# Non-local layer: all four value tiles in full precision, two side by side in output halves

## The chip, the core and the metric

The kernel runs on one core of one Trainium2 chip. A core has a matrix engine (PE, with its weight loads listed apart as PEld), three engines for elementwise work (DVE, ACT, POOL), a queue engine that starts DMAs (SP), a main on-chip memory, and eight accumulator banks that PE writes and DVE and ACT read. The engines run on their own programs and meet at semaphores. The metric is the device time of one execution, in microseconds.

## The reference

Four images of 128 channels and 64x64 = 4096 positions pass through two layers. The first is an attention layer with a group normalisation; the change does not touch it. The second is a non-local layer, on `x` as the first left it:

```python
theta = jnp.einsum('oc,bcn->bon', theta_w, xf) + theta_b[:, None]
phi   = jnp.einsum('oc,bcn->bon', phi_w, xf) + phi_b[:, None]
g     = jnp.einsum('oc,bcn->bon', g_w, xf) + g_b[:, None]
scores = jnp.einsum('bci,bcj->bij', theta, phi)
attention = jax.nn.softmax(scores, axis=-1)
out = jnp.einsum('bci,bij->bcj', g, attention)
out = jnp.einsum('oc,bcn->bon', W_w, out) + W_b[:, None]
return x + out.reshape(b, c, h, w)
```

theta, phi and g have 64 channels. The softmax runs over j, and the product with g sums over i: row i of the exponentials is scaled by one number, the reciprocal of its sum, and that number can go into g instead. All of it is float32.

## The kernel before, in words

For each image the first layer runs in eight groups of 512 rows, then the second layer in eight groups of 512 rows i. A group of the second layer has 16 score tiles: four quarters q of 1024 columns j, and in each four tiles t of 128 rows.

A score tile (`scores_1`, line 478, written S in the order strings) is four matmuls of 512 columns into one of two `score_slot` tiles of two banks each. DVE takes the row maximum (`maximum_1`, M), ACT writes the exponentials and their sums into the tile `work` (`exp_1`, E), and that gives the slot back. The two slots take turns strictly. The projection for theta (T, quarter 1) and that for the rows of g (G, quarter 3) each take one turn of a slot too.

The value product (`pv` in `iteration_1`, line 536, written P) works on the exponentials of the group before, so PE has scores of one group and values of another in one loop. Each quarter has its own sum of two banks, `bank_pair0` or `bank_pair1`, which DVE adds to `acc` in memory (`add_sum`, A). The four tiles of a quarter go two ways:

- Tiles 0 and 1 ("whole"): POOL multiplies 64 rows of g by the softmax weights into the left half of a 128-column operand whose right half is zero (`gwh`), and PE multiplies it with the float32 exponentials as they are, in two matmuls (line 545).
- Tiles 2 and 3 ("split"): ACT copies the exponentials as a high part (`hi`, line 743, H), DVE subtracts it for a low part (`lo`, line 945, L), POOL splits the weighted g likewise into 64 + 64 columns, and PE runs four matmuls in the short float32 format, high and low part by two halves of 512 (line 555).

Rows 0 to 63 and 64 to 127 of `acc` are added by the output projection, whose weight holds W twice.

The work has no scheduler. `PE_ORDER`, `ACT_ORDER` and `DVE_ORDER` (lines 56 to 64) give each engine its order by quarter, and each waits at a semaphore for what it needs. The softmax weights of a group are made at the end of its fourth quarter, for tiles 0 and 1 first: offsets (D0) after M1, factors on ACT, row sums (R0) and weights (W0) on DVE, and then the products of g on POOL. An exponential of the new group overwrites `work` only when the value product of that quarter and tile has been made, or the low part has been taken. A group of the second layer has P in a pass more than S: the first pass has no P, seven passes in a loop have both, and the last has P only, with the output projection, the statistics of the next image and the final sum between.

Of the kernel before, what the change touches and what calls it, by code (L numbers as in the profile page):

```python
# [17 lines left out]
F32 = mybir.dt.float32  # L18
# [5 lines left out]
P = 128  # L24
# [23 lines left out]
WHOLE = (0, 1)  # L48
SPLIT = (2, 3)
HALVES = (slice(0, 2), slice(2, 4))  # L50
NW, NS = len(WHOLE), len(SPLIT)
HL_RING = 4
# [10 lines left out]
DVE_ORDER = ("M0 L2 M1 L3 M2 M3".split(), "L2 T0 M0 L3 M1 A0 M2 M3".split(), "L2 M0 L3 M1 A1 M2 M3".split(),  # L63
             "L2 G0 M0 L3 M1 D0 M2 A2 R0 M3 W0 D1 A3 R1 W1".split())


# [72 lines left out]
def build(nc, x, out, w):  # L139
    with ExitStack() as ctx:  # L140
# [23 lines left out]
        hlh = [r[:, 2 * L + i * 2 * QW:2 * L + i * 2 * QW + QW] for i in range(HL_RING)]  # L164
        hll = [r[:, 2 * L + i * 2 * QW + QW:2 * L + (i + 1) * 2 * QW] for i in range(HL_RING)]
        ghl = [r[:, o + i * N:o + (i + 1) * N].rearrange("p (t c) -> p t c", t=NT) for i in range(2)]
# [12 lines left out]
        gtmp = sb("g_weighted", [P, NS * CI])  # L179
        gwh = [sb(f"g_whole{i}", [P, NW, P]) for i in range(2)]  # L180
# [66 lines left out]
        s_max1, s_hi1, s_lo1 = sem("max1"), sem("p1_hi"), sem("p1_lo")  # L247
# [3 lines left out]
        s_gw, s_gt, s_gh, s_g = sem("g_whole_ready"), sem("g_weighted"), sem("g_hi"), sem("g_ready")  # L251
        s_masks, s_pick = sem("masks_ready"), sem("picks_ready")
        s_pvs = [sem(f"pv1_split{i}") for i in range(HL_RING)]
        s_pvf = sem("pv1_whole")
# [84 lines left out]
        def _(sp):  # L339
            for s in (*s_free, *s_lo, *s_oev, *s_pv, *s_t, *s_pvs, *s_acc, s_pr, s_h1, s_h2):  # L340
                sp.sem_inc(s, CREDIT)
# [14 lines left out]
            def end_of_batch(b, following):  # L356

                sp.wait_ge(s_pvs[NS - 1], b * (NG * NQ * NS // HL_RING) + (NG - 1) * (NQ * NS // HL_RING) + 1 + CREDIT)
                load(following)
                store(b)  # L360
# [13 lines left out]
        def _(pe):  # L374
# [131 lines left out]
            def iteration_1(b, g, has_pv, has_scores):  # L506
# [29 lines left out]
                def pv(n):  # L536
                    q, t = n // NT, n % NT
                    a = pair[q % 2]
                    if t == 0:
                        pe.wait_ge(s_acc[q % 2], gi(2, CREDIT + q // 2))  # L540
                    if t in WHOLE:
                        i = WHOLE.index(t)
                        pe.wait_ge(s_gw, gi(NQ * NW, q * NW + i + 1))
                        for c in range(2):
                            ins = mm(a[:, c * N:(c + 1) * N], gwh[q % 2][:, i, :],  # L545
                                     f[:, q, t, c * N:(c + 1) * N], start=(t == 0), stop=False)
                        ins.then_inc(s_pvf, 1)
                    else:
                        i = SPLIT.index(t)
                        m = q * NS + i  # L550
                        pe.wait_ge(s_g, gi(NQ * NS, m + 1))
                        pe.wait_ge(s_lo1, gi(NQ * NS, m + 1))
                        for part in (hlh, hll):
                            for c in range(2):
                                ins = mm(a[:, c * N:(c + 1) * N], ghl[q % 2][:, i, :],  # L555
                                         part[m % HL_RING][:, c * N:(c + 1) * N],
                                         start=False, stop=(t == NT - 1 and part is hll))
                        ins.then_inc(s_pvs[m % HL_RING], 1)

                for q in range(1 if first_run else 0, NQ):  # L560
# [3 lines left out]
                    for what in PE_ORDER[q]:  # L564
                        if what == "P" and has_pv:
                            pv(q * NT + np_)
                            np_ += 1
# [7 lines left out]
                        if not has_scores and q == NQ - 1 and what == "P" and np_ == 2:  # L575
                            group_mean(b + 1, slot[U_STATS % 2], Uses(pe, b))
# [73 lines left out]
        def _(act):  # L650
# [79 lines left out]
            def iteration_1(b, g, has_pv, has_scores):  # L730
# [4 lines left out]
                def hi(n):  # L735

                    q, t = n // NT, n % NT
                    if q == NQ:
                        home = score_home(uses, b, t, first_run)
                        act.wait_ge(home.s_free, home.given_up)  # L740
                    m = q * NS + SPLIT.index(t)
                    act.wait_ge(s_pvs[m % HL_RING], gi(NQ * NS // HL_RING, CREDIT + m // HL_RING))
                    act.activation(hlh[m % HL_RING], f[:, q % NQ, t, :], ACT.Copy).then_inc(s_hi1, 1)  # L743

# [7 lines left out]
                def exp1(n):  # L752
# [3 lines left out]
                    if has_pv and t in WHOLE:  # L756
                        act.wait_ge(s_pvf, gi(NQ * NW, q * NW + WHOLE.index(t) + 1))
                    elif has_pv:
                        act.wait_ge(s_lo1, gi(NQ * NS, q * NS + SPLIT.index(t) + 1))
# [6 lines left out]
                for q in range(1 if first_run else 0, NQ):  # L766
                    if first_run and q == NQ - 2:
                        phi_hi(b, NQ - 1)
                    for what in ACT_ORDER[q]:
                        kind, i = what[0], int(what[1])  # L770
                        if kind == "H" and (has_pv if q * NT + i < NQ * NT else has_scores):
                            hi(q * NT + i)
# [48 lines left out]
        def _(dve):  # L821
# [105 lines left out]
            def iteration_1(b, g, has_pv, has_scores):  # L927
# [6 lines left out]
                def add_sum(q):  # L934
                    m = q * NS + NS - 1
# [320 lines left out]
```

## Time and profile before

| | |
|---|---|
| median of 3 runs | 3542.41 us (3541.6 to 3542.53) |
| profiled execution, its span | 3543.4 us |
| PE busy, share of the span | 3384.2 us, 96% |
| DVE busy | 2703.9 us, 76% |
| ACT busy | 2258.3 us, 64% |
| POOL busy | 873.8 us, 25% |

The profiled execution and its span are the same thing here, since the span runs from the first instruction to the last. In the rows below L545 is line 545 of the kernel before. A matmul's length in a row has its modelled end in it, so the pace of a stream is read from the distance of two starts. A float32 matmul of the program stands as two records, each with its own weight load; one in the short format stands as one.

### The profile page before, as it was taken

Reading aid. Unit: us, or ns where it says so; the run is one execution under the profiler, and the core shown is the slowest. Engines: PE = TensorE matmul, PEld = TensorE weight load, DVE = VectorE, ACT = ScalarE, POOL = GpSimd, SP = SyncE. Lnnn points to the kernel's source line nnn. Section 1 sums busy time; section 2 is a strip of 40 time slices with the busy share of each in tenths; the row PEclk is TensorE's granted clock in tenths of the full one; section 3 lists DMA queues with packets and bytes.
Section 4 is the critical chain, followed back from the end, with each engine's and each line's share of the span. In section 5 each row is a group of like instructions: output and inputs, shape, how many; then the busy total and the mean of one; then the engine's idle time right before and its main releaser. Section 6 shows DMA issues by size and latency. Waiting matters only on the chain.

```text
span 3543.4 us, 49211 instructions
## 1 busy us (share of the span) xinstructions
PE 3384.2 (96%) x15368; PEld 2459.7 (69%) x15368; DVE 2703.9 (76%) x3409; ACT 2258.3 (64%) x3785; POOL 873.8 (25%) x1365
## 2 busy tenths in 40 slices
PE   6999999999899999999989999999998999998998
PEld 5878785555678887556568878756556788875665
DVE  6767767888677767888867667779886677668888
ACT  4666666666466666666546666666655666666664
POOL 1121213333111121333302112233330212124333
PEclk9999999999999999999999999999999999999999
DMA  1000000000100000000010000000001000000001
GB/s 54 0 0 0 0 1 1 0 0 23 49 0 0 0 0 1 1 0 0 30 43 0 0 0 0 1 1 0 0 36 37 0 0 0 0 1 1 0 0 48
DMA packets 8634, 28.83 MB, mean 8 GB/s; under 512 B 2786, under 2 KB 3426, under 8 KB 8034
## 3 DMA queue, kind: packets, MB, share of 16 engines
q1 hardware_dynamic: 7296, 27.53, 2.1%
q8 instruction: 42, 0.69, 0.1%
q14 instruction: 46, 0.38, 0.0%
q10 hardware_dynamic: 1250, 0.23, 0.0%
HBM read 19.37 MB, written 8.39 MB: 8 GB/s over the span
## 4 chain that ended last, share of the span: by engine, by line
PE 78%; DVE 11%; issue 7%; ACT 3%; POOL 1%; DVEq 0%; SPq 0%; ACTq 0%; DMA 0%; POOLq 0%
PE score_slot L394 20%; PE bank_pair L413 13%; PE bank_pair L545 8%; PE score_slot L485 7%; PE bank_pair L423 7%; PE bank_pair L425 7%; PE bank_pair L424 7%; DVE st L873 5%; PE bank_pair L555 3%; DVE acc L938 2%; DVE operands_r L945 1%; PE score_slot L441 1%; ACT work L666 1%; PE score_slot L589 1%; PE score_slot L524 1%
## 5 line engine op out<-in xcount | busy, mean ns | idle before, releaser
L882 DVE TENSOR_TENSOR operands_r<-bank_pair,operands_r 128x512 fp32r<-128x512 f32 x1024 | 706.8, 691 | 542.9 <-ACT operands_r L676 539.2
L676 ACT ACTIVATE operands_r<-bank_pair 128x512 fp32r<-128x512 f32 x1024 | 612.2, 598 | 601.9 <-PE bank_pair L413 595.5
L394 PE MATMUL score_slot<-operands_r 128*128 128x512 f32 x3072 | 841.3, 409 | 9.8 <-ACT work L655 9.2
L666 ACT ACTIVATE work<-score_slot,st 128x1024 f32<-128x1024 f32 x488 | 544.4, 1115 | 407.4 <-DVE st L873 399.3
L485 PE MATMUL score_slot<-operands_r 128*128 128x512 f32 x1952 | 621.9, 441 | 42.0 <-ACT work L666 33.9
L873 DVE TENSOR_REDUCE st<-score_slot 128x1 f32<-128x1024 f32 x488 | 596.1, 1221 | 82.3 <-PE score_slot L485 73.3
L413 PE MATMUL bank_pair<-ident,work 128*128 128x128 f32 x4096 | 616.5, 273 | 2.2
L912 DVE TENSOR_REDUCE st<-score_slot 128x1 f32<-128x1024 f32 x496 | 606.0, 1222 | 14.0 <-PE score_slot L394 7.2
L394 PEld LDWEIGHTS score_slot<-operands_r 128*128 128x128 f32 x3072 | 540.7, 189 | 108.7 <-ACT work L655 10.0
L413 PEld LDWEIGHTS bank_pair<-ident,work 128*128 128x128 f32 x4096 | 504.6, 140 | 155.9 <-DVE operands_r L882 30.1
L655 ACT ACTIVATE work<-score_slot,st 128x1024 f32<-128x1024 f32 x512 | 569.3, 1112 | 32.9 <-DVE st L912 23.8
L485 PEld LDWEIGHTS score_slot<-operands_r 128*128 128x128 f32 x1952 | 353.5, 189 | 245.3 <-ACT work L666 99.8
L545 PE MATMUL bank_pair<-work,g_whole 128*128 128x512 f32 x1024 | 485.1, 599 | 33.0 <-POOL g_whole L1176 33.0
L423 PE MATMUL bank_pair<-operands_r 128*128 128x512 f32 x1024 | 463.6, 453 | 0.0
L425 PE MATMUL bank_pair<-operands_r 128*128 128x512 f32 x1024 | 403.5, 394 | 0.0
L424 PE MATMUL bank_pair<-operands_r 128*128 128x512 f32 x1024 | 400.2, 391 | 0.0
L1143 POOL TENSOR_TENSOR weights_spread<-weights_transposed,pick_tile 64x512 fp32r<-64x512 f32 x32 | 33.0, 1033 | 1461.9 <-DVE weights_transposed L891 1461.9
L945 DVE TENSOR_TENSOR operands_r<-work,operands_r 128x1024 fp32r<-128x1024 f32 x256 | 337.9, 1326 | 1.3
L545 PEld LDWEIGHTS bank_pair<-work,g_whole 128*128 128x128 f32 x1024 | 192.6, 190 | 200.8 <-issue 136.3
L555 PE MATMUL bank_pair<-operands_r 128*128 128x512 f32 x1024 | 280.9, 403 | 10.2 <-POOL operands_r L1186 10.2
L743 ACT ACTIVATE operands_r<-work 128x1024 fp32r<-128x1024 f32 x256 | 263.8, 1047 | 32.1 <-PE bank_pair L555 32.1
L555 PEld LDWEIGHTS bank_pair<-operands_r 128*128 128x128 f32 x1024 | 188.8, 189 | 81.9 <-issue 28.4
(145 smaller groups left out, 2992.6 us busy)
## 6 DMA issues: line engine op xcount, KB each, us to landing
work<-in_x SPq DMA_DIRECT2D x20, 512.0 KB, 5.8
x_residual<-in_x SPq DMA_DIRECT2D x4, 2048.0 KB, 7.8
out<-x_residual SPq DMA_DIRECT2D x16, 512.0 KB, 3.4
wk_sb<-wk_t ACTq DMA_DIRECT2D x1, 64.0 KB
wo_sb<-wo_t ACTq DMA_DIRECT2D x1, 64.0 KB
wq_sb<-wq_t SPq DMA_DIRECT2D x1, 64.0 KB
wv_sb<-wv SPq DMA_DIRECT2D x1, 64.0 KB
wth_sb<-theta_w_t ACTq DMA_DIRECT2D x1, 32.0 KB
```

Of the source, the lines that this page charges most:

```text
L394: ins = mm(s[:, c * N:(c + 1) * N], a[:, t * P:(t + 1) * P], kk[:, q * QW + c * N:q * QW + (c + 1) * N], start=first, stop=last)
L413: ins = pe.transpose(t_bank[n % 2][:, t * P:(t + 1) * P], p0[(n // MT) % 2][:, t, (n % MT) * P:(n % MT + 1) * P], ident[:, :])
L423: mm(ob, vh[:, c], pth[n % PT_RING], start=(j == 0), stop=False)
L424: mm(ob, vl[:, c], pth[n % PT_RING], start=False, stop=False)
L425: mm(ob, vh[:, c], ptl[n % PT_RING], start=False, stop=(j == MT - 1)).then_inc(s_pv[n % PT_RING], 1)
L485: ins = mm(home.bank[:, c * N:(c + 1) * N], th[:, t * P:(t + 1) * P], ph[:, q * QW + c * N:q * QW + (c + 1) * N], start=first, stop=not first)
L545: ins = mm(a[:, c * N:(c + 1) * N], gwh[q % 2][:, i, :], f[:, q, t, c * N:(c + 1) * N], start=(t == 0), stop=False)
L666: act.activation(f[:, q, t, :], home.bank[:, :], ACT.Exp, bias=nm1[:, q, t:t + 1], accum_out=z1[:, q, t:t + 1]).then_inc(home.s_free, 1)
L676: act.activation(pth[n % PT_RING], t_bank[n % 2], ACT.Copy).then_inc(s_hi, 1)
L873: dve.tensor_reduce(nm1[:, q, t:t + 1], home.bank[:, :], AXX, ALU.max, negate=True).then_inc(s_max1, 1)
L882: dve.tensor_tensor(ptl[n % PT_RING], t_bank[n % 2], pth[n % PT_RING].bitcast(F32), ALU.subtract).then_inc(s_lo[n % 2], 1)
L912: dve.tensor_reduce(dst, slot[u % 2][:, :], AXX, ALU.max, negate=True).then_inc(s_max, 1)
```

## The change

All four tiles of a quarter go the "whole" way, and two at a time. POOL makes one 64-column operand for each tile (`gw`). PE takes tiles 0 and 1 as one block, then tiles 2 and 3 as another: in each, for each half of 512 columns, the first tile goes into rows 0 to 63 of the sum and the second into rows 64 to 127. The copies H, the subtractions L and the split of g are gone, with their semaphores. The exponentials of two tiles wait for their block. A quarter is now P S S P S S on PE, where P is such a block.

```diff
-PE_ORDER = ("SPSPPSSP", "PTSPSPPSS", "PSPSPSPS", "PGSPSSPSP")
+TILES = ((0, 1), (2, 3))
+PE_ORDER = ("PSSPSS", "PTSSPSS", "PSSPSS", "PGSSPSS")
-ACT_ORDER = ("H2 H3 E0 E1 H6 E2 E3".split(), "H3 T0 E0 E1 H6 E2 E3".split(), "H3 E0 E1 H6 E2 E3".split(),
-             "H3 E0 E1 D0 E2 E3 D1".split())
+ACT_ORDER = ("E0 E1 E2 E3".split(), "T0 E0 E1 E2 E3".split(), "E0 E1 E2 E3".split(), "E0 D0 E1 E2 E3 D1".split())
...
-             "L2 G0 M0 L3 M1 D0 M2 A2 R0 M3 W0 D1 A3 R1 W1".split())
+DVE_ORDER = ("M0 M1 M2 M3 A0".split(), "T0 M0 M1 M2 M3 A1".split(), "M0 M1 M2 M3 A2".split(),
+             "G0 M0 M1 D0 M2 R0 W0 M3 D1 A3 R1 W1".split())
...
-                        for c in range(2):
-                            ins = mm(a[:, c * N:(c + 1) * N], gwh[q % 2][:, i, :],
-                                     f[:, q, t, c * N:(c + 1) * N], start=(t == 0), stop=False)
-                        ins.then_inc(s_pvf, 1)
-                    else:
...
+                    pe.wait_ge(s_gw[half], gi(NQ, q + 1))
+                    for c in range(2):
+                        for i, t in enumerate(TILES[half]):
+                            ins = mm(a[i * CI:(i + 1) * CI, c * N:(c + 1) * N], gw[q % 2][:, t, :],
+                                     f[:, q, t, c * N:(c + 1) * N], start=(half == 0), stop=(half == 1))
+                    ins.then_inc(s_pv1[half], 1)
...
+                    if has_pv:
+                        act.wait_ge(s_pv1[t // 2], gi(NQ, q + 1))
...
+                def weighted_rows(q, half):
+                    if q == 0:
+                        pool.wait_ge(s_w1[half], gi(1, 1))
+                    for t in TILES[half]:
+                        ins = pool.tensor_tensor(gw[q % 2][:, t, :], rows[:, t, :],
+                                                 wgt1[:, q, t:t + 1].broadcast_to([P, CI]), ALU.mult)
+                    ins.then_inc(s_gw[half], 1)
```

PE's program at the start of the loop, quarter 0, before (L485 is a score tile, L545 a whole value tile, L555 a split one):

```order
L485 MATMUL score_slot1<-operands_r 128x512 x4
L540 ISA
L543 ISA
L545 MATMUL bank_pair0<-work,g_whole0 128x512 x2
L514 REGISTER_ALU
L482 REGISTER_ALU
L485 MATMUL score_slot0<-operands_r 128x512 x4
L543 REGISTER_ALU
L545 MATMUL bank_pair0<-work,g_whole0 128x512 x2
L555 MATMUL bank_pair0<-operands_r 128x512 x4
L514 REGISTER_ALU
L485 MATMUL score_slot1<-operands_r 128x512 x4
```

The same place after the change (L474 is a score tile, L533 a block of two value tiles; 64x512 is the output of one matmul):

```order
L533 MATMUL bank_pair0<-work,g_weighted0 64x512 x4
L471 ISA
L474 MATMUL score_slot1<-operands_r 128x512 x4
L503 REGISTER_ALU
L471 REGISTER_ALU
L474 MATMUL score_slot0<-operands_r 128x512 x4
L533 MATMUL bank_pair0<-work,g_weighted0 64x512 x4
L503 REGISTER_ALU
L474 MATMUL score_slot1<-operands_r 128x512 x4
L503 REGISTER_ALU
L471 REGISTER_ALU
L474 MATMUL score_slot0<-operands_r 128x512 x4
```

A value block now opens the loop, where a score tile stood, and eight value matmuls of 64 output rows replace four of 128 rows and eight in the short format in each quarter.

DVE's program at the end of the loop, quarter 3, before (L873 is a maximum, L967 and L970 the offsets D, L938 an add A, L979 and L981 the row sums R, L988 and L990 the weights W):

```order
L970 TENSOR_TENSOR st1<-st1 128x4x2
L873 TENSOR_REDUCE st1<-score_slot1 128x1
L936 REGISTER_ALU
L938 TENSOR_TENSOR acc<-bank_pair0,acc 128x1024
L977 REGISTER_ALU
L979 TENSOR_TENSOR st1<-st1 128x4x2
L981 TENSOR_REDUCE st1<-st1 128x2
L873 TENSOR_REDUCE st1<-score_slot0 128x1
L988 RECIPROCAL st1<-st1 128x2
L990 TENSOR_TENSOR st1<-st1 128x4x2
```

And after (L836 is a maximum, L926 ends D0, L935 and L937 are R0, L944 and L946 W0):

```order
L926 TENSOR_TENSOR st1<-st1 128x4x2
L836 TENSOR_REDUCE st1<-score_slot1 128x1
L933 REGISTER_ALU
L935 TENSOR_TENSOR st1<-st1 128x4x2
L937 TENSOR_REDUCE st1<-st1 128x2
L944 RECIPROCAL st1<-st1 128x2
L946 TENSOR_TENSOR st1<-st1 128x4x2
L836 TENSOR_REDUCE st1<-score_slot0 128x1
```

The first weights now stand ahead of the last maximum, and the add of quarter 2 has gone from between.

## Rows read from the trace of the kernel before

**Rows 1.** Stretches of one image; busy us (instructions) by engine, clock, DMA share, GB/s.

```profile
568.92:609.08 40.16, 36.98 (x127) 24.04 (x128) 34.75 (x41) 29.18 (x47) 14.29 (x37) 0.96 0.00 1
...
774.40:815.79 41.39, 39.53 (x139) 24.81 (x138) 37.04 (x43) 27.73 (x44) 14.45 (x37) 1.00 0.00 0
...
857.17:868.53 11.36, 9.05 (x38) 5.89 (x36) 9.97 (x17) 6.37 (x11) 2.21 (x6) 1.00 0.00 0
868.53:906.92 38.39, 31.02 (x85) 16.18 (x85) 29.68 (x40) 11.47 (x15) 14.44 (x31) 0.95 0.29 107
```

**Rows 2.** Chain of waits in one group, in order: start, us, what.

```profile
683.60 1.72 PE bank_pair L545 x4
685.32 0.92 PE score_slot L485 x4
686.24 0.93 PE bank_pair L555 x4
```

**Rows 3.** DVE by line, 650.51 to 815.79: busy us, mean ns, idle before.

```profile
L945 DVE TENSOR_TENSOR operands_r<-work,operands_r 128x1024 fp32r<-128x1024 f32 x33 | 43.9, 1330 | 0.1
```

**Rows 4.** Timeline around one score slot's turn: start, us, engine, line, [idle before].

```profile
678.49 1.11 ACT L666 ACTIVATE work<-score_slot,st 128x1024 f32<-128x1024 f32 x1 [1.19 <-DVE st L873]
...
679.75 1.21 PE L485 MATMUL score_slot<-operands_r 128*128 128x512 f32 x4 [0.28 <-ACT work L666]
...
681.00 1.23 DVE L873 TENSOR_REDUCE st<-score_slot 128x1 f32<-128x1024 f32 x1 [0.27 <-PE score_slot L485]
...
682.25 1.12 ACT L666 ACTIVATE work<-score_slot,st 128x1024 f32<-128x1024 f32 x1 [0.28 <-DVE st L873]
```

**Rows 5.** Timeline of PE around a 64-row matmul pair (L441) among whole-array ones.

```profile
549.19 0.39 PE L425 MATMUL bank_pair<-operands_r 128*128 128x512 f32 x1
549.51 0.73 PE L441 MATMUL score_slot<-weights_spread,pick_quarter 64*128 64x512 f32 x2
550.17 0.50 PE L423 MATMUL bank_pair<-operands_r 128*128 128x512 f32 x1
550.50 0.39 PE L424 MATMUL bank_pair<-operands_r 128*128 128x512 f32 x1
```

**Rows 6.** Timeline of PE's weight loads there, and in a whole value tile.

```profile
549.51 0.29 PEld L441 LDWEIGHTS score_slot<-weights_spread,pick_quarter 64*128 64x128 f32 x2 [0.35 <-issue]
...
653.42 0.19 PEld L545 LDWEIGHTS bank_pair<-work,g_whole 128*128 128x128 f32 x1 [0.24 <-issue]
```

**Rows 7.** Timeline of the projections T and G in the slots.

```profile
650.51 1.00 PE L532 MATMUL score_slot<-wg_sb,x_stage 128*128 128x64 f32 x8
...
672.11 1.02 PE L524 MATMUL score_slot<-x_residual,wth_sb 128*128 x2
...
673.25 0.69 ACT L750 ACTIVATE operands_r<-score_slot,vec 128x512 fp32r<-128x512 f32 x1 [0.16 <-PE score_slot L524]
...
673.97 0.76 DVE L824 SCALAR_TENSOR_TENSOR operands_r<-score_slot,vec,operands_r 64x512 fp32r<-64x512 f32 x1 [1.06 <-ACT operands_r L750]
```

**Rows 8.** Timeline of the softmax weights: row sums and weights, POOL's product, PE.

```profile
660.89 0.17 DVE L990 TENSOR_TENSOR st<-st 128x8 f32<-128x8 f32 x1
...
661.14 0.54 POOL L1176 TENSOR_TENSOR g_whole<-g_rows,st 128x64 f32<-128x64 f32 x2 [1.36 <-DVE st L990]
...
661.49 1.98 PE L545 MATMUL bank_pair<-work,g_whole 128*128 128x512 f32 x4 [0.47 <-POOL g_whole L1176]
...
662.51 0.15 DVE L979 TENSOR_TENSOR st<-st 128x8 f32<-128x8 f32 x1
...
663.10 0.17 DVE L990 TENSOR_TENSOR st<-st 128x8 f32<-128x8 f32 x1
```

**Rows 9.** Timeline of DVE at the loop's start and at the image's end.

```profile
578.72 0.17 DVE L990 TENSOR_TENSOR st<-st 128x8 f32<-128x8 f32 x1
...
886.96 4.84 DVE L1023 BATCH_NORM_STATS2 bst<-work 128x6 f32<-128x512 f32 x8
...
901.37 0.15 DVE L1042 RECIPROCAL gn<-gn 128x1 f32<-128x1 f32 x1
```

More of the change, by code:

```diff
@@ L178, in build @@
         gsb = sb("g_rows", [P, NT * CI])
-        gtmp = sb("g_weighted", [P, NS * CI])
-        gwh = [sb(f"g_whole{i}", [P, NW, P]) for i in range(2)]
+        gw = [sb(f"g_weighted{i}", [P, NT, CI]) for i in range(2)]
         ident, gmat, ones = sb("ident", [P, P]), sb("gmat", [P, P]), sb("ones", [P, P])
@@ L250, in build @@
             for n in ("nmin1", "diff1", "efac1", "ez1", "zsum1", "zrec1", "wgt1")]
-        s_gw, s_gt, s_gh, s_g = sem("g_whole_ready"), sem("g_weighted"), sem("g_hi"), sem("g_ready")
+        s_gw = [sem(f"g_weighted_{half}") for half in ("first", "second")]
         s_masks, s_pick = sem("masks_ready"), sem("picks_ready")
-        s_pvs = [sem(f"pv1_split{i}") for i in range(HL_RING)]
-        s_pvf = sem("pv1_whole")
+        s_pv1 = [sem(f"pv1_{half}") for half in ("first", "second")]
         s_acc = [sem(f"acc_added{i}") for i in range(2)]
@@ L534, in grows, with pv @@
                     ins.then_inc(s_full[u % 2], 1)
-                def pv(n):
-                    q, t = n // NT, n % NT
+                def pv(q, half):
                     a = pair[q % 2]
-                    if t == 0:
+                    if half == 0:
                         pe.wait_ge(s_acc[q % 2], gi(2, CREDIT + q // 2))
-                    if t in WHOLE:
-                        i = WHOLE.index(t)
-                        pe.wait_ge(s_gw, gi(NQ * NW, q * NW + i + 1))
-                        for c in range(2):
-                            ins = mm(a[:, c * N:(c + 1) * N], gwh[q % 2][:, i, :],
-                                     f[:, q, t, c * N:(c + 1) * N], start=(t == 0), stop=False)
-                        ins.then_inc(s_pvf, 1)
-                    else:
[L549 to L558, printed above, removed]
+                    pe.wait_ge(s_gw[half], gi(NQ, q + 1))
[4 more added lines that the diff above has]
+                    ins.then_inc(s_pv1[half], 1)
                 for q in range(1 if first_run else 0, NQ):
@@ L574, in iteration_1 @@
                             ns += 1
-                        if not has_scores and q == NQ - 1 and what == "P" and np_ == 2:
+                        if not has_scores and q == NQ - 1 and what == "P" and np_ == 1:
                             group_mean(b + 1, slot[U_STATS % 2], Uses(pe, b))
@@ L956, in g_rows @@
                     if has_pv:
-                        dve.wait_ge(s_g, gi(NQ * NS, NQ * NS))
+                        for half in range(2):
+                            dve.wait_ge(s_gw[half], gi(NQ, NQ))
                     dve.tensor_tensor(gsb[:, :].rearrange("p (t c) -> p t c", t=NT),
@@ L997, in iteration_1 @@
                         kind, i = what[0], q * NT + int(what[1])
-                        if kind == "L" and (has_pv if i < NQ * NT else has_scores):
-                            lo(i)
                         if kind == "M" and has_scores:
@@ L1002, in iteration_1 @@
                         if kind == "A" and has_pv:
+                            if not has_scores and int(what[1]) == NQ - 1:
+                                offset_moment(b + 1, slot[U_STATS % 2])
                             add_sum(int(what[1]))
@@ L1005, in iteration_1 @@
                                 final_sum(b, int(what[1]) - 1)
-                            if not has_scores and int(what[1]) == NQ - 2:
-                                offset_moment(b + 1, slot[U_STATS % 2])
                         if kind == "T" and has_scores:
@@ L1122, in _ @@
             pool.memset(zeros[:, :], 0.0)
-            for i in range(2):
-                pool.memset(gwh[i][:, :, :], 0.0)
             blocks = gmat[:, :].rearrange("p (a c) -> p a c", c=GROUP_CHANNELS)
```

60 lines of the change are left out of this document (7 added, 53 removed).

## The prediction, made before the changed kernel ran

> **What bounds the kernel now.** I cut one image at the G projections, which recur once in a group, and read the busy time between them [rows 1]. A group of the loop takes 41.39 us; PE is busy for 39.53 and DVE for 37.04 of them, ACT for 27.73. No engine is free enough to be forgotten, so I followed the chain of waits through a group. It goes along PE for most of the way: a whole value tile holds it 1.72 us, a score tile 0.92, a split value tile 0.93 [rows 2]. So four records of a float32 matmul go by in 1.72 us (0.43 each), four of the short format in 0.92 (0.23 each). Where the chain leaves PE it goes through DVE's maxima, subtractions and adds.
>
> The second limit is the score slot. From a score tile's start to its maximum are 1.25 us (679.75 to 681.00), from there to the exponential 1.25, from an exponential's start to the next score tile in the slot 1.26 (678.49 to 679.75) [rows 4]: 3.76 us for a turn, two slots, so two tiles in 3.76 us at best.
>
> **What goes.** DVE loses eight subtractions a group of 1.33 us [rows 3], 10.6 of its 37.04; ACT loses eight copies. DVE is left with about 26 us, less than the 35 that PE has below, so neither sets the pace, and the removed work is worth only what PE waited for it. POOL keeps four products a quarter, and has 27 us free [rows 1]. So the price is decided on PE, in the slots, and at the weights.
>
> **The value block.** Before, a quarter's values hold PE for 2 x 1.72 + 2 x 0.93 = 5.30 us [rows 2]. After, it is two blocks of four float32 matmuls, eight records each. One after the other they last 8 x 0.43 = 3.42 us (6.84 a quarter); if the two row halves of a sum run at one time, the least is four records, 1.71 us (3.42 a quarter). I take a value between. The two records of one matmul use the same half, so the second must follow the first; if instructions start in program order, the second tile's first record can start only beside the first tile's second. The block then goes first, both, both, both, last: five record times, 2.14 us. No row shows two halves at once; the bounds are 1.71 and 3.42.
>
> Each block also stands between tiles that use the whole array. The nearest row is the 64-row pair L441 [rows 5]: from 549.19 to 550.50 four matmuls start, which at 0.23 would take 0.92; they take 1.31. Going into a part of the array and back cost 0.39 us, and its weight load sat idle for 0.35 us first, where it could have run ahead [rows 6]. For 64 columns no row has a price; it lies between nothing and 0.39, and I take 0.39, the only switch in the trace. So a block X = 2.14 + 0.39 = 2.53 us, and a half quarter, P S S, H = 2.53 + 2 x 0.92 = 4.37 us. That is over the slots' 3.76: PE sets the pace.
>
> The Trainium skill ("TensorE: Matmul & The Clock Gate", Part 3, Measured speedup vs the span model) gives the span of tiles side by side as one matmul and about 4 ns for each further tile, measured also for three column tiles. By it the block would be four record times with nothing on top, 1.71 us; it does not say that this holds for the two records of a float32 matmul.
>
> **A group.** Eight half quarters, 8 x 4.37 = 34.96 us. T and G add their streams, 0.85 (two records of 0.43) and 1.00 us [rows 7]. T also holds its slot for 1.14 + 0.72 + 0.76, about 2.68 us, until DVE has read it [rows 7]; the second score tile after it takes that slot and would have come after 0.85 + 0.92, so it waits 0.91. G is read soon enough to cost only its stream.
>
> Then an added wait. The loop now opens with a block, which needs W0 and POOL's product; before, a score tile stood first and covered part of this. From the third score tile of quarter 3: 1.25 to its maximum, 1.22 for it, 0.59 to the weights' start (662.51 to 663.10), 0.25 to POOL, 0.54 for two products, 0.08 to PE [rows 4, 8]: 3.93 us, where the two score tiles that PE has left take 1.84. So 2.09 us in which PE waits, and everything behind the block in its order with it. Period: 34.96 + 0.85 + 0.91 + 1.00 + 2.09 = 39.81 us against 41.39, a gain of 1.58.
>
> DVE's add of a quarter falls after its fourth maximum, before the next score tile is full; the block that needs that sum's banks comes a quarter later. POOL's products for quarters 1 to 3 wait for the same adds and are made a quarter ahead. I cost both at nothing; uncovered, an add would put its own length, about that of a maximum, on PE's path. The exponential E1 of quarter 3 now waits for the factors D0, 0.3 us later than its maximum allows, beside PE's block: nothing.
>
> **An image.** Six periods: 6 x 1.58 = 9.5 us. From a block's loop start to G I count 6 x 4.37 + 2.53 + 0.85 + 0.91 = 30.51 us. The first period begins with the pass without values: its G is at 568.92, its first weights at 578.72 [rows 9], and with POOL 0.25 + 0.54 + 0.08 the first block starts 10.67 after G; 10.67 + 30.51 = 41.18 against 40.16 [rows 1], a loss of 1.0. The stretch from the last G to the last pass is 39.81 - 30.51 = 9.30 against 11.36, a gain of 2.1. In the last pass the subtractions and copies that PE waited for are gone; but the statistics of the next image, 4.84 us of DVE [rows 9], now stand behind the add of quarter 2, and PE's next block waits for the mean made from them. I get, from the first block: quarters 0 and 1 to 9.6 us (the second block waits 3.6 for W1), projection to 11.3, quarter 2 to 15.4, add and final sum to 18.8, statistics and mean to 24.3, last block 26.6, projection and final sum to 30.1, where the gains start; before, they started 901.37 - 868.53 = 32.84 after. Gain 2.7. Together 9.5 - 1.0 + 2.1 + 2.7 = 13.3 us an image, 53 for four. The profiled execution spans 3543.4 us, 1.0 over the median shown; 3542.4 - 53 = 3489 us.
>
> **Rivals.** Each 0.1 us of X is worth some 5.5 us an image, so the sum turns at X near 2.8.
>
> Quicker overlap: either the switch is hidden (X = 2.14) or the block has four record times and the switch (2.10). H = 3.98, period 31.84 + 4.85 = 36.69; six times 4.7, 1.7, 2.5 and 3 make 35.4 an image: 3401 us. Both at once give 1.71, and the slots bind at 3.76: period 34.9, 3350. For it: the loads of one tile run beside another's stream today. Against: rows 5 have a switch that is not hidden.
>
> No overlap, the side where it is slower: PE streams one matmul at a time whatever rows it fills, and the half-filled array costs the whole time. X = 3.42, or 3.81 with the switch; H 5.26 or 5.65, period 46.9 or 50.1; with 5.5 or 8.7 lost in each of six and 11 to 15 in the rest, 3720 to 3810 us. The change would then not do what it says. For it: no row shows two matmuls at once. Against: the program gives the two tiles separate column ranges of the array, and nothing else in the block ties them.
>
> Loads not hidden: each stage of the block waits for its weights. A load lasts 0.19 us and stands in the stream's shadow today [rows 6]. Five stages of 0.43 + 0.19 and the switch give X = 3.48, about 3730 us. The skill speaks against the change here ("TensorE: Matmul & The Clock Gate", Part 3, The mechanism): a load runs beside a matmul only if its row group differs, and both halves use all rows. Rows 6 have loads of whole tiles, same rows, beside streams, so the trace does not bear it out as it stands.
>
> **Chances.** Forecast 0.36, quicker overlap 0.25, loads not hidden 0.10, no overlap 0.29. About 0.2% is what a measurement of this kernel can tell from no change. Of the forecast 0.32 is faster and 0.04 lies across the turn at X = 2.8; faster 0.57, same 0.03, slower 0.40. The overlapping cases alone span 3401 to 3540 us; the range for eight in ten goes from 3390 to 3760, and leaves out the full 1.71 us block and the dearer half of no overlap.
>
> **What would show it.** In the profile after: the distance from a block's first record to the score tile behind it is X; starts of records into the two halves at the same time mean overlap, and five distances of 0.43 the staircase. The weight load at a block's edges shows the switch. PE's longest wait should be for POOL's product at the loop's start, about 2 us a group, and the G projections should lie 39.8 us apart. The forecast is wrong if a block lasts over 2.8 us, or if the chain leaves PE for the slots.

## The result, and the profile after

| | before | after |
|---|---|---|
| median of 4 runs | 3542.45 us | 3396.74 us (3392.91 to 3397.34) |
| ratio, 95% interval | | 0.9586 [0.9572, 0.9599] |
| span of the profiled execution | 3543.4 us | 3394.4 us |
| mean granted clock | 0.994 | 0.990 |

The kernel became 146 us faster; the forecast was 53 us (3489 us). The direction and the range held, the size did not. What happened is the rival that the forecast calls quicker overlap, at 3401 us, in its second form: four record times and the switch.

The stretches of one image after, to be read beside [rows 1]; the columns are the same. The first two lines are the first two periods of the loop, in the first image; then a settled one, then the last G to the last pass, then the last pass to the first matmul of the next image:

```profile
570.21:607.96 37.75, 33.26 (x130) 17.01 (x130) 26.89 (x35) 22.03 (x40) 7.24 (x21) 0.95 0.00 1
607.96:645.82 37.86, 35.55 (x140) 16.51 (x138) 26.70 (x35) 19.75 (x36) 7.24 (x21) 0.95 0.00 0
...
718.19:754.35 36.16, 33.92 (x140) 16.09 (x139) 26.70 (x35) 19.73 (x36) 7.24 (x21) 1.00 0.00 0
...
826.72:835.53 8.81, 7.20 (x34) 4.14 (x32) 6.53 (x12) 4.61 (x9) 2.36 (x6) 1.00 0.00 0
835.53:871.35 35.82, 26.59 (x84) 8.49 (x85) 21.21 (x35) 4.33 (x7) 3.63 (x14) 0.86 0.31 112
```

A settled period lasts 36.16 us, where 41.39 stood before and 39.81 were forecast. DVE has 26.70 us of work in it, as forecast. The chain of waits through a group (start, us, what) says what sets the pace:

```profile
692.73 2.04 PE score_slot L474 x8
694.77 1.87 PE bank_pair L533 x8
696.63 2.15 PE score_slot L474 x8
...
700.65 1.07 PE score_slot L513 x2
...
701.82 0.70 ACT operands_r L717
...
702.54 0.77 DVE operands_r L787
...
703.35 1.19 PE score_slot L474 x4
```

It runs along PE: a block 1.87 us, two score tiles 2.04 to 2.15, over and over, and leaves PE only where T is read (ACT 0.70, DVE 0.77), at the softmax weights and for the first score tile's maximum. Where [rows 2] had tiles of 1.72, 0.92 and 0.93, there are two kinds of step left. Over the whole program PE now has 90% of the chain, and DVE 4%.

Inside one block, PE and then its weight loads (start, us, engine, line, [idle before]):

```profile
704.47 1.94 PE L533 MATMUL bank_pair<-work,g_weighted 128*64 128x512 f32 x8
706.34 2.11 PE L474 MATMUL score_slot<-operands_r 128*128 128x512 f32 x8
```

```profile
704.47 0.20 PEld L533 LDWEIGHTS bank_pair<-work,g_weighted 128*64 128x64 f32 x4 [0.36 <-issue]
704.96 0.14 PEld L533 LDWEIGHTS bank_pair<-work,g_weighted 128*64 128x64 f32 x2 [0.29 <-issue]
705.38 0.14 PEld L533 LDWEIGHTS bank_pair<-work,g_weighted 128*64 128x64 f32 x2 [0.29 <-issue]
```

Eight matmul records and the score tile behind them 1.87 us later: two records at a time. The trace has the single starts, in us:

```
704.473 704.480 | 704.954 704.960 | 705.383 705.389 | 705.813 705.818 | next score tile 706.341
```

Four stages, 0.43 us apart but for the first (0.48), each with two records that start 5 to 7 ns apart; the score tile follows the last pair by 0.53. That the two of a pair are in different halves of the array does not stand in the trace; it is worked out under Tile by tile. The loads go in pairs too, and from the second stage on they lie under the streams. Those at 704.47 did not run ahead: PEld is idle for 0.36 us before them, and the first matmul starts with them.

### The profile page after: what moved, and what is told of

Same layout as the page of the kernel before. It is cut to its first block, busy times and chain, and to the rows that moved or that the text cites. A ratio compares the mean times of both kernels' runs of the same rounds, so it can differ in the third digit from the quotient of the medians.

```text
span 3394.4 us, 47225 instructions
## 1 busy us (share of the span) xinstructions
PE 3213.9 (95%) x15368; PEld 2189.7 (65%) x15368; DVE 2376.5 (70%) x3153; ACT 2002.4 (59%) x3529; POOL 629.2 (19%) x851
## 4 chain that ended last, share of the span: by engine, by line
PE 90%; issue 4%; DVE 4%; ACT 2%; POOL 1%; SPq 0%; DMA 0%; DVEq 0%; ACTq 0%; POOLq 0%
PE score_slot L383 21%; PE bank_pair L533 14%; PE bank_pair L402 13%; PE score_slot L474 13%; PE bank_pair L412 7%; PE bank_pair L414 7%; PE bank_pair L413 7%; PE score_slot L430 1%; PE score_slot L566 1%; DVE operands_r L787 1%; PE score_slot L513 1%; PE score_slot L521 1%; PE score_slot L390 1%; PE score_slot L484 1%; PE score_slot L593 1%
## 5 line engine op out<-in xcount | busy, mean ns | idle before, releaser
L383 PE MATMUL score_slot<-operands_r 128*128 128x512 f32 x3072 | 842.1, 409 | 9.8 <-ACT work L632 9.2
L836 DVE TENSOR_REDUCE st<-score_slot 128x1 f32<-128x1024 f32 x488 | 581.3, 1220 | 215.5 <-PE score_slot L474 213.7
L875 DVE TENSOR_REDUCE st<-score_slot 128x1 f32<-128x1024 f32 x496 | 606.1, 1222 | 14.0 <-PE score_slot L383 7.3
L383 PEld LDWEIGHTS score_slot<-operands_r 128*128 128x128 f32 x3072 | 541.4, 189 | 108.3 <-ACT work L632 10.0
L402 PEld LDWEIGHTS bank_pair<-ident,work 128*128 128x128 f32 x4096 | 504.9, 140 | 155.7 <-DVE operands_r L845 30.1
L474 PE MATMUL score_slot<-operands_r 128*128 128x512 f32 x1952 | 545.8, 416 | 40.8 <-DVE operands_r L787 26.1
L533 PE MATMUL bank_pair<-work,g_weighted 128*64 128x512 f32 x2048 | 504.5, 617 | 48.8 <-POOL g_weighted L1123 48.8
L474 PEld LDWEIGHTS score_slot<-operands_r 128*128 128x128 f32 x1952 | 338.5, 189 | 299.2 <-ACT work L643 153.3
L412 PE MATMUL bank_pair<-operands_r 128*128 128x512 f32 x1024 | 464.1, 453 | 0.0
L414 PE MATMUL bank_pair<-operands_r 128*128 128x512 f32 x1024 | 403.7, 394 | 0.0
L413 PE MATMUL bank_pair<-operands_r 128*128 128x512 f32 x1024 | 400.6, 391 | 0.0
L533 PEld LDWEIGHTS bank_pair<-work,g_weighted 128*64 128x64 f32 x2048 | 127.2, 138 | 300.8 <-issue 223.8
L1123 POOL TENSOR_TENSOR g_weighted<-g_rows,st 128x64 f32<-128x64 f32 x512 | 133.8, 293 | 509.8 <-DVE acc L900 411.7
L412 PEld LDWEIGHTS bank_pair<-operands_r 128*128 128x128 f32 x1024 | 193.7, 189 | 50.0 <-issue 31.7
L414 PEld LDWEIGHTS bank_pair<-operands_r 128*128 128x128 f32 x1024 | 192.2, 188 | 43.9
L413 PEld LDWEIGHTS bank_pair<-operands_r 128*128 128x128 f32 x1024 | 194.9, 190 | 28.1 <-issue 8.6
```

The source lines that it names most:

```text
L383: ins = mm(s[:, c * N:(c + 1) * N], a[:, t * P:(t + 1) * P], kk[:, q * QW + c * N:q * QW + (c + 1) * N], start=first, stop=last)
L402: ins = pe.transpose(t_bank[n % 2][:, t * P:(t + 1) * P], p0[(n // MT) % 2][:, t, (n % MT) * P:(n % MT + 1) * P], ident[:, :])
L412: mm(ob, vh[:, c], pth[n % PT_RING], start=(j == 0), stop=False)
L413: mm(ob, vl[:, c], pth[n % PT_RING], start=False, stop=False)
L414: mm(ob, vh[:, c], ptl[n % PT_RING], start=False, stop=(j == MT - 1)).then_inc(s_pv[n % PT_RING], 1)
L474: ins = mm(home.bank[:, c * N:(c + 1) * N], th[:, t * P:(t + 1) * P], ph[:, q * QW + c * N:q * QW + (c + 1) * N], start=first, stop=not first)
```

## The experiments

Each is the changed kernel with one edit, and in the last three two or three of these, timed in three rounds against the kernel before on the same chip. The median of before was 3546 to 3547 us in those comparisons, so that lines are best compared by their ratios.

| | median, us | ratio to before, 95% | settled period, us |
|---|---|---|---|
| the change | 3396.7 | 0.9586 [0.9572, 0.9599] | 36.16 |
| tile by tile | 3396.2 | 0.9581 [0.9565, 0.9597] | 36.2 |
| full width, nothing beside | 3752.7 | 1.0591 [1.0573, 1.0609] | 47.0 |
| DVE work put back | 3613.2 | 1.0191 [1.0174, 1.0208] | 44.2 |
| ACT work put back | 3411.5 | 0.9629 [0.9613, 0.9645] | 36.6 |
| weights first | 3379.3 | 0.9527 [0.9511, 0.9543] | 35.78 |
| score tile first | 3381.1 | 0.9532 [0.9517, 0.9548] | 36.10 |
| statistics early | 3369.1 | 0.9503 [0.9488, 0.9519] | 36.16 |
| all three | 3392.8 | 0.9566 [0.9550, 0.9582] | 36.6 and 38.2 |
| weights and statistics | 3353.3 | 0.9457 [0.9441, 0.9472] | 35.79 |
| score tile and statistics | 3360.7 | 0.9471 [0.9453, 0.9489] | 36.08 |

**Tile by tile: does the order of the program pair the halves?** The two loops of a block change places, so that one tile's two matmuls stand ahead of the other's.

```diff
-                    for c in range(2):
-                        for i, t in enumerate(TILES[half]):
+                    for i, t in enumerate(TILES[half]):
+                        for c in range(2):
```

> The block's four matmuls stand tile by tile (first tile, both column halves; then the second tile), where the changed kernel has them by column halves with the two tiles next to each other. If the two row halves of the array advance on their own, each taking its next record as soon as it is free, the order inside a block doesn't matter: a block still has four stages of 0.43 us, 1.87 us to the score tile behind it, and the time is that of the changed kernel, 3397 us within 10. If a record can only run beside the one next to it in the program (in order, as the prediction's staircase had it), only the middle of the block overlaps: six or seven stages, 2.7 to 3.2 us a block, 0.86 to 1.29 us more in each of eight blocks a group, 3600 to 3720 us.

The time is the same. PE's rows of one block, as above:

```profile
706.44 1.94 PE L533 MATMUL bank_pair<-work,g_weighted 128*64 128x512 f32 x8
708.31 2.16 PE L474 MATMUL score_slot<-operands_r 128*128 128x512 f32 x8
```

Again 1.87 us, in four stages (706.440 and 706.454, 706.920 and 706.934, 707.349 and 707.363, 707.779 and 707.792). The two of a pair start 14 ns apart, where it was 5 to 7 ns. If a pair is made of the same record of either tile, its two stand four places apart in this program and two in the other, and the distance doubles with the places; the two records of one matmul would stand next to each other in both programs. So the second of a pair belongs to the other tile, and the fifth record of this program starts ahead of its second. Each half of the array takes its own records as it comes free, and a record that waits for its half does not hold up those for the other. (The trace does not name the tile of a record; this is worked out from the starts.) The staircase rested on starts in program order; that assumption falls.

**Full width: is it the overlap, or the lighter DVE and ACT?** POOL writes each operand into one half of 128 columns whose other half is zero. The sums are the same, no tile lies beside another, and the removed work of DVE and ACT stays away. The lines that make the operand 128 columns wide are left out here.

```diff
-                            ins = mm(a[i * CI:(i + 1) * CI, c * N:(c + 1) * N], gw[q % 2][:, t, :],
-                                     f[:, q, t, c * N:(c + 1) * N], start=(half == 0), stop=(half == 1))
+                            ins = mm(a[:, c * N:(c + 1) * N], gw[q % 2][:, t, :],
+                                     f[:, q, t, c * N:(c + 1) * N], start=(half == 0 and i == 0),
+                                     stop=(half == 1 and i == 1))
```

> Same product, same order of P and S, no high and low parts, but each tile's 64 columns stand in a 128-column operand with zeros in the other half, so every value matmul uses the whole array and none can stand beside another. If the gain is the overlap of the two halves, a block has eight records in a row, 3.42 us, and the kernel is slower than the one before: period about 47 us, 3700 to 3730 us. If the gain is that DVE and ACT lost their copies and subtractions, it stays under 3542 us. The weight load of a block should run ahead here, without the gap of about 0.3 us that a change of the array's division has in the changed kernel.

The chain of waits in this kernel:

```profile
677.06 1.84 PE score_slot L474 x8
678.90 3.43 PE bank_pair L533 x8
```

Slower than before by 5.9%: without the overlap the lighter DVE and ACT do not make the kernel faster. PE has 6.86 us of values a quarter here and had 5.30 before, 6.2 us more a group, and the settled period is 5.6 longer, so what the lighter engines give back by themselves is small; this run does not price it apart from the new wait at the loop's start. (Of the 28 periods 11 last some 48.7 us, where the clock is 0.96; that is most of what the time lies over the expected 3730.) The rows also price the switch cleanly. A block falls from 3.43 to 1.87, which is half (1.71) and 0.16; two score tiles rise from 1.84 to 2.04, by 0.20. So going into half-wide tiles and back costs 0.36 us a block. What a period has beside its eight blocks and sixteen score tiles is 47.0 - 8 x 5.27 = 4.8 us here and 36.16 - 8 x 3.91 = 4.9 in the change; the forecast had 4.85.

**DVE work put back.** Eight subtractions of 1024 columns a group, two in a quarter behind the first two maxima, near where the low parts had stood; their results are used by nothing. They take 1.23 us each, the removed ones took 1.33 [rows 3].

```diff
-DVE_ORDER = ("M0 M1 M2 M3 A0".split(), "T0 M0 M1 M2 M3 A1".split(), "M0 M1 M2 M3 A2".split(),
-             "G0 M0 M1 D0 M2 R0 W0 M3 D1 A3 R1 W1".split())
+DVE_ORDER = ("M0 L0 M1 L1 M2 M3 A0".split(), "T0 M0 L2 M1 L3 M2 M3 A1".split(), "M0 L4 M1 L5 M2 M3 A2".split(),
+             "G0 M0 L6 M1 L7 D0 M2 R0 W0 M3 D1 A3 R1 W1".split())
...
+                            dve.tensor_tensor(r[:, 2 * L:2 * L + QW], r[:, 2 * L + QW:2 * L + 2 * QW].bitcast(F32),
+                                              r[:, 2 * L + 2 * QW:2 * L + 3 * QW].bitcast(F32),
+                                              ALU.subtract).then_inc(s_extra, 1)
```

> The changed kernel with eight extra subtractions of 1024 columns a group on DVE, of the size and kind of those that went, on columns that nothing of the second layer reads. DVE's busy time in a group goes from 26.7 to about 37 us, over the 36.2 that a group takes. If the removed DVE work was worth only what PE waited for it, and PE sets the pace, the time moves by less than 20 us. If the removal was needed to let PE run at its new pace, DVE binds: a period of 38 to 41 us, 3450 to 3540 us.

A settled group, and the chain in it (L475 is a score tile, L837 a maximum, L957 an added subtraction, L644 an exponential):

```profile
702.32:746.52 44.20, 37.07 (x141) 16.83 (x139) 35.76 (x43) 20.09 (x36) 7.90 (x21) 0.92 0.00 0
```

```profile
691.51 1.87 PE bank_pair L534 x8
693.38 1.14 PE score_slot L475 x4
...
694.54 0.06 DVE st L837
694.60 0.87 issue
...
695.68 1.22 DVE operands_r L957
696.90 1.15 DVE st L837
...
698.16 0.92 issue
699.08 0.20 ACT work L644
...
699.32 1.20 PE score_slot L475 x4
700.52 1.87 PE bank_pair L534 x8
```

This cost more than I had expected. The period is 44.20 us, 8.0 longer than that of the change, for 9.9 us of subtractions. The chain shows why: a maximum, the subtraction behind it in DVE's order, the next maximum, its exponential, and only then is a slot free. A quarter takes 9.01 us (quarter 2, 691.51 to 700.52), where two of 3.91 would be 7.82. DVE is busy for 35.76 of the 44.20 us and yet sets the pace, because its work stands inside the slots' turn. Quarters 1 and 2 lose about 1 us each in this way. Most of the 8.0 us is lost elsewhere: from G to the first block of the loop are 3.2 us more than in the change, and in quarter 0 behind it 2.8, of which the first block has 1.7. In quarter 3 the subtractions also delay the weights, and the clock of the group is 0.92; PE waits 2.64 us for a slot there, then for POOL's product, and the block behind lasts nearly twice as long:

```profile
666.73 2.08 PE L475 MATMUL score_slot<-operands_r 128*128 128x512 f32 x4 [2.64 <-ACT work L644]
...
670.04 3.67 PE L534 MATMUL bank_pair<-work,g_weighted 128*64 128x512 f32 x8 [1.24 <-POOL g_weighted L1129]
```

Other places for the subtractions were not tried.

**ACT work put back.** Eight copies of 1024 columns a group, behind the second and the fourth exponential of each quarter.

```diff
-ACT_ORDER = ("E0 E1 E2 E3".split(), "T0 E0 E1 E2 E3".split(), "E0 E1 E2 E3".split(), "E0 D0 E1 E2 E3 D1".split())
+ACT_ORDER = ("E0 E1 H0 E2 E3 H1".split(), "T0 E0 E1 H2 E2 E3 H3".split(), "E0 E1 H4 E2 E3 H5".split(),
+             "E0 D0 E1 H6 E2 E3 D1 H7".split())
...
+                            act.activation(r[:, 3 * L:3 * L + QW], r[:, 3 * L + QW:3 * L + 2 * QW].bitcast(F32),
+                                           ACT.Copy).then_inc(s_extra, 1)
```

> The changed kernel with eight extra copies of 1024 columns a group on ACT, of the size and kind of those that went, behind the second and fourth exponential of each quarter. ACT's busy time in a group goes from 19.7 to about 28 us of 36.2. If ACT has that slack, the time moves by less than 10 us. If the copies hold up the exponentials and with them the score slots, up to 1.05 us of each is lost: 3450 us and more.

```profile
684.36:722.60 38.24, 35.56 (x141) 16.51 (x139) 26.72 (x35) 27.23 (x44) 7.28 (x21) 0.96 0.00 0
722.60:759.14 36.54, 33.91 (x140) 16.09 (x138) 26.68 (x35) 27.21 (x44) 7.25 (x21) 1.00 0.00 0
```

A group of 7.5 us more ACT work costs 0.4 us (second line), and 1.7 more where the clock falls to 0.96 (first line): about 15 us in all. By this, ACT's copies had hardly any part in the gain.

**Weights first and score tile first: the wait that the change added.** After the change the block at the start of the loop waits for its weights, as these rows show (the third score tile of quarter 3, ACT's factors D0 and the exponential E1, the fourth score tile, the first step of the row sums, the weights, POOL, the block):

```profile
686.86 1.20 PE L474 MATMUL score_slot<-operands_r 128*128 128x512 f32 x4
686.96 0.21 ACT L729 ACTIVATE st<-st 128x8 f32<-128x8 f32 x1 [0.32 <-DVE st L926]
687.10 1.11 ACT L643 ACTIVATE work<-score_slot,st 128x1024 f32<-128x1024 f32 x1
...
688.35 1.20 PE L474 MATMUL score_slot<-operands_r 128*128 128x512 f32 x4 [0.30 <-ACT work L643]
...
689.23 0.16 DVE L935 TENSOR_TENSOR st<-st 128x8 f32<-128x8 f32 x1
...
689.83 0.28 DVE L946 TENSOR_TENSOR st<-st 128x8 f32<-128x8 f32 x1
...
690.19 0.54 POOL L1123 TENSOR_TENSOR g_weighted<-g_rows,st 128x64 f32<-128x64 f32 x2
...
690.79 1.94 PE L533 MATMUL bank_pair<-work,g_weighted 128*64 128x512 f32 x8 [1.24 <-POOL g_weighted L1123]
```

From the third score tile to the block are 690.79 - 686.86 = 3.93 us, of which two tiles fill 1.84. The first edit makes the weights earlier, the second puts a score tile into the gap:

```diff
-... "E0 D0 E1 E2 E3 D1".split())
+... "E0 E1 D0 E2 E3 D1".split())
-             "G0 M0 M1 D0 M2 R0 W0 M3 D1 A3 R1 W1".split())
+             "G0 M0 M1 D0 R0 W0 M2 M3 D1 A3 R1 W1".split())
```

> In quarter 3 DVE makes the row sums and weights of tiles 0 and 1 (R0, W0) ahead of the maximum M2 instead of behind it, and ACT writes the exponential E1 ahead of the factors D0. If the wait of a group's first value block for these weights is on the path that sets the period, as the prediction had it (2.1 us a group), the weights are there about 0.9 us sooner and the period falls by that: 28 periods, 25 us, 3372 us. If the maximum M2, now 0.9 us later, comes onto the path in its place through the score slots, the time stays within 8 us of 3397.

```diff
-PE_ORDER = ("PSSPSS", "PTSSPSS", "PSSPSS", "PGSSPSS")
+PE_ORDER = ("SPSPSS", "PTSSPSS", "PSSPSS", "PGSSPSS")
```

> Quarter 0 on PE is S P S P S S instead of P S S P S S, so one score tile (0.92 us) stands between the last one of the group before and the first value block. If the wait for the weights can be filled with it, a period loses 0.5 to 0.9 us: 3372 to 3383 us. If the wait only moves to the second block, which needs the weights of tiles 2 and 3, or the exponential that waits for the block holds its slot longer, the time stays within 8 us of 3397 or rises.

Both times fall by about half a per cent, and neither edit saves the whole 2.09 us a group. Weights first in the loop, where the block starts 3.40 us after the third score tile:

```profile
686.14 2.16 PE L474 MATMUL score_slot<-operands_r 128*128 128x512 f32 x8
689.54 1.94 PE L533 MATMUL bank_pair<-work,g_weighted 128*64 128x512 f32 x8 [1.24 <-POOL g_weighted L1123]
```

PE is still idle for 1.24 us, since the score tile ahead of it came sooner as well. The settled period falls by 0.38 us; 28 times that is 10.6 of the 17.4 us. With the score tile first the gap fills, but that score tile waits for its slot: the one before it in the slot started at 650.06, and 3.75 us later, which is the slot's turn of 3.76 [rows 4], it starts:

```profile
653.81 1.19 PE L474 MATMUL score_slot<-operands_r 128*128 128x512 f32 x4 [1.05 <-ACT work L643]
```

The settled period falls by only 0.06 us, 1.7 us in 28. Some of the rest is the clock: in the first image, and there alone, the second period was 37.86 us at 0.95 (first group of rows after), and is now:

```profile
607.40:643.50 36.10, 34.11 (x140) 16.04 (x140) 26.66 (x35) 19.74 (x35) 7.26 (x21) 1.00 0.00 0
```

The four first periods are 2.5 us shorter together. But half of the gain, 7.4 us, lies where the edit changes nothing, in the first layer and the pass without values: from the gains to the first G of images 2, 3 and 4 the change takes 543.21, 547.86 and 546.53 us, at clocks of 0.99 to 1.00, and this kernel 543.35, 543.51 and 543.30 at 1.00. No run shows that the order of PE brings that.

**Statistics early: the wait in the last pass.** The statistics of the next image move from the third quarter of the last pass to the second.

```diff
-                    if not has_scores and q == NQ - 2:
+                    if not has_scores and q == 1:
```

> In the last pass of an image DVE takes the next image's statistics (4.8 us) behind quarter 1 instead of quarter 2. In the changed kernel PE waits 4.7 us for them ahead of its last block, and that block then runs at 1.2 GHz, 3.7 us instead of 1.9. If this is a loss of its own that the change brought, both go: 4.5 to 6 us an image, 3373 to 3379 us. If the statistics only wait for the transfer of the image instead, or the add of quarter 2 that now stands behind them is late in their place, the gain is under 1.5 us an image.

The last pass after the change, without this edit (L977 the statistics, L575 the matmul on their mean, L533 the last block, L996 the start of the gains):

```profile
852.97 4.83 DVE L977 BATCH_NORM_STATS2 bst<-work 128x6 f32<-128x512 f32 x8
...
858.26 0.59 PE L575 MATMUL score_slot<-mv,gmat 128*128 128x1 f32 x2 [4.67 <-DVE mv L982]
...
858.78 3.68 PE L533 MATMUL bank_pair<-work,g_weighted 128*64 128x512 f32 x8
...
866.08 0.15 DVE L996 RECIPROCAL gn<-gn 128x1 f32<-128x1 f32 x1
```

And with it:

```profile
852.43 1.94 PE L533 MATMUL bank_pair<-work,g_weighted 128*64 128x512 f32 x8
854.30 0.38 PE L575 MATMUL score_slot<-mv,gmat 128*128 128x1 f32 x2
854.61 1.94 PE L533 MATMUL bank_pair<-work,g_weighted 128*64 128x512 f32 x8
```

PE's wait of 4.67 us is gone, and the block behind it lasts 1.94 us in the record instead of 3.68. The time falls by 27.7 us, 6.9 an image.

**Combinations.** The three edits together, then two pairs.

> The three orders of the other runs together. If each is a wait of its own on the path, the gains add up to 50 to 70 us: 3327 to 3347 us. If the first two fill the same wait, the sum falls short of them by what the smaller gives.

> The changed kernel with the weights of a group made earlier (D0 before E2 on ScalarE; R0, W0 before M2 on VectorE) and the statistics of the last pass taken a quarter of a group's four quarters earlier, in its second. If the two gains have different causes, as I think (a wait of each group, a wait of each image), they add: 3396.7 - 17.5 - 27.7, about 3351 us. If the earlier statistics only exchange their wait for the one that the earlier weights bring, the time stays at 3369 to 3380 us.

> The changed kernel with a score step ahead of the first value block of a group and the statistics of the last pass taken earlier. Adding gives 3396.7 - 15.6 - 27.7, about 3353 us. In the last pass there are no score steps, so that the statistics find the same room as without the first edit; if the two do collide, it is 3369 to 3381 us.

All three together lose most of the gain, where I had expected to lose the smaller of the first two gains at worst. One row of that kernel shows where:

```profile
692.22 1.20 PE L474 MATMUL score_slot<-operands_r 128*128 128x512 f32 x4 [2.15 <-ACT work L643]
```

The score tile that now opens the loop needs the slot of the third tile of quarter 3, whose maximum the other edit had moved behind the weights (it starts at 687.92, so that the slot's turn is 4.30 us): two cures of one wait take from each other. These two were not run without the statistics, but either of them keeps its settled period beside the statistics. Weights and statistics add up: 3353.3 us measured, 3351 from the sum of the single gains. Score tile and statistics give 3360.7 where the sum gave 3353; there the same three stretches take 546.6 to 546.9 us, 3.3 more each than with the score tile alone. Weights and statistics together have the lowest median, 0.9457 of before, though the intervals of the two pairs overlap; from the last G to the next image it takes 37.36 us at the full clock, where the change takes 44.63 (826.72 to 871.35):

```profile
824.26:861.62 37.36, 29.84 (x118) 11.52 (x117) 27.28 (x46) 8.76 (x16) 5.98 (x20) 1.00 0.29 108
```

## Why the prediction was right or wrong

**The step that failed: the five-stage staircase of the block.** "... if instructions start in program order, the second tile's first record can start only beside the first tile's second. The block then goes first, both, both, both, last: five record times, 2.14 us." The block has four stages. Its start to the next score tile is 1.87 us with the way in and out, and two blocks behind each other in the last pass (846.16) go at 0.43 a stage without a gap between them. Tile by tile shows the cause: by its starts either half advances on its own, and the program's order between the halves does not matter. With the switch at 0.36, X is 1.71 + 0.36 = 2.07 us where the sum had 2.53. That is 0.46 a block and 8 x 0.46 = 3.7 us a period: 39.81 - 3.7 = 36.1, and 36.16 was measured. The Trainium skill ("TensorE: Matmul & The Clock Gate", Part 3, Measured speedup vs the span model) gives tiles side by side the span of one matmul and some 4 ns for each further tile. The trace agrees, for the two records of a float32 matmul as well: the starts here are 5 to 7 ns apart. I had put four record times among the rivals and chosen against them on an assumption that no row bore out.

**The switch: right.** 0.39 us taken from [rows 5], 0.36 measured. It was one row, a pair of 64 rows, carried over to 64 columns; that it came so near is in part luck.

**The loads: right.** They last 0.14 us, where [rows 6] had 0.19 for a whole tile, and stand under the streams, in one stage's time for the next; only those of a block's first stage do not run ahead, and that time is in the switch. The Trainium skill ("TensorE: Matmul & The Clock Gate", Part 3, The mechanism) has a load overlap a matmul only where its row group differs, which the forecast weighed against the change. The trace does not agree: both halves use all rows, and the loads at 704.96 and 705.38 run while the streams do.

**The rest of a group: right.** T's slot made PE wait from 702.36 (701.44 + 0.92) to 703.35, 0.99 us for 0.91 [rows 7]. (The terms that the forecast names for T's slot, 1.14 + 0.72 + 0.76, make 2.62 and not 2.68; by them it would have been 0.85.) The weights took 3.93 us from the third score tile, to the hundredth what was added up from [rows 4, 8], so 2.09 us in which PE waits. Part of it is an earlier wait than I named: the exponential E1 behind D0, costed at nothing, makes the last score tile start 0.57 us late (688.35 instead of 687.78); with weights first, where E1 stands ahead of D0, the two tiles follow each other. It costs nothing of its own only because the weights are later still. POOL's other products and the adds of the sums stay hidden, as said: PE waits for POOL once a group.

**"The removed work is worth only what PE waited for it": true of the sum, and misleading.** In the change DVE is off the path. But with DVE's subtractions put back the same overlap gives 44.2 us a period, longer than before. With them at those places PE cannot keep its 3.91 us a half quarter; the comparison of busy times, 26 with 35, could not show how much, since DVE at 35.76 of 44.20 already sets the pace. ACT's copies were worth 0.4 us a group.

**An image.** Measured from the profiles of the first image: the next one's first matmul moves from 906.92 to 871.35, by 35.6 us. The seven periods from the first G to the last fall from 288.25 to 256.51 (31.7; the forecast had 8.5), and last G to next image from 49.75 to 44.63 (5.1), while the first G comes 1.3 later. The first period is 37.75, not 41.18: it holds seven blocks, and with the true one 41.18 - 7 x 0.46 = 38.0. The second has some 1.7 us more than a settled one, at a clock of 0.95; in the other three images it has not. From the last G to the last pass are 8.81 us for 9.30, one block's 0.46 again. In the last pass the gains, the step of [rows 9], start 30.55 us into it (866.08 - 835.53) for 30.1, and that is near by luck: the matmul on the mean came at 22.73 us (858.26) where the forecast had 24.3, since the blocks are shorter, and then the last block ran at half the clock, 3.6 us instead of 1.9, which had no place in the sum.

**The chances.** With 0.25 the case that happened had less weight than the forecast (0.36) and the loss (0.29), though it differed from the forecast by one unproved rule. The range, 3390 to 3760, just holds 3396.7.

## What to carry to other kernels

Price two half-wide float32 matmul tiles side by side as one, add some 0.4 us (0.36 here) each time PE goes from whole tiles to half-wide ones and back, and lay such blocks behind one another where sums and slots allow it. An engine whose work stands inside the turn of a shared buffer can set the pace while its busy share is 80%; count its instructions between two hand-overs of the buffer, not its total. Cure a wait in one place: two edits that fill the same gap can cost what each had gained.

## What the hardware showed unexpectedly

The two records of a float32 matmul hold only their own half of the array: by the starts in tile by tile, records of the other tile that stand later in the program start ahead of the second of them (14 ns behind the first).

A stretch in which PE waits can cost twice. After PE's 4.67 us wait the block that follows lasts 3.68 us in the record against 1.94, and after 2.64 and 1.24 us beside the added DVE work it lasts 3.67: half the granted clock, 1.2 instead of 2.4 GHz (0.50 from 858.78 to 862.40). The last pass has a mean granted clock of 0.86, and of 1.00 where the statistics come early. The length of the wait alone does not tell: after 1.24 us at the loop's start of a settled group the block runs at the full clock (1.94), after 1.29 us in the first image's second period it lasts 3.39, and in full width the same wait of 1.84 us is followed by a block of 3.70 us in the record (673.36) or by one of 5.40 (767.38).
